# Gated channel attention on 8 cores: loads and stores in turns of 4 MB on one DMA queue, and each right half scaled during its own image

**Trace summary.** How to read it: one execution, slowest core, us unless ns; L and a number is a source line. 1 busy time by engine, 2 the same in 40 slices (tenths; PEclk the granted TensorE clock), 3 DMA queues, 4 the chain that set the end, 5 groups by cost and what they waited for, 6 DMA issues and landing times.

```text
span 205.4 us, 1209 instructions; the slowest of 8 cores (200.1 to 205.4 us)
## 1 busy us (share of the span) xinstructions
PE 152.5 (74%) x352; PEld 72.7 (35%) x352; DVE 71.0 (35%) x81; ACT 73.0 (36%) x89; POOL 4.4 (2%) x11
## 2 busy tenths in 40 slices
PE   0002539999999999999999999999999999600000
PEld 0000424444644544464445445444544454100000
DVE  1093010323223429522322873043249295200000
ACT  0085397764300099951007996300393000000000
POOL 8000000000000000000000000000000000000000
PEclk9999999988888888888888888888888888855555
DMA  4899999999999999999999999999999999999994
GB/s 117 194 303 319 367 341 329 360 345 333 327 357 335 341 325 399 380 360 306 217 348 297 313 309 278 370 399 353 359 353 338 346 351 351 345 356 358 327 410 165
DMA packets 6613, 67.17 MB, mean 327 GB/s; under 512 B 720, under 2 KB 720, under 8 KB 1744
## 3 DMA queue, kind: packets, MB, share of 16 engines
q1 hardware_dynamic: 6464, 67.11, 96.9%
q10 hardware_dynamic: 144, 0.01, 0.0%
HBM read 33.56 MB, written 33.55 MB: 327 GB/s over the span
## 4 chain that ended last, share of the span: by engine, by line
PE 44%; DMA 35%; ACT 3%; DVE 2%; issue 2%; SPq 1%; DVEq 0%; ACTq 0%
PE att L355 40%; DMA img<-x 22%; DMA out<-img 13%; ACT sum_junk L205 2%; PE z_left L329 2%; PE z_left L324 1%; DVE img L277 1%; PE z_right L345 1%; PE z_left L337 1%; SPq L143 1%; ACT prob L217 0%; DVE left_rep L258 0%; DVE prob L270 0%; ACT tanh_q L212 0%; DVE half_q L263 0%
## 5 line engine op out<-in xcount | busy, mean ns | idle before, releaser
L355 PE MATMUL att<-img,prob 128*128 128x512 f32 x256 | 137.8, 705 | 1.0 <-DVE prob L270 1.0
L355 PEld LDWEIGHTS att<-img,prob 128*128 128x128 f32 x256 | 56.3, 224 | 72.1 <-issue 72.1
L277 DVE SCALAR_TENSOR_TENSOR img<-att,img 128x1024 f32<-128x1024 f32 x32 | 39.1, 1223 | 80.3 <-PE att L355 80.3
L205 ACT ACTIVATE sum_junk<-img 128x2048 bf16<-128x2048 f32 x32 | 61.1, 1909 | 9.8 <-DMA img<-x 8.0
L324 PE MATMUL z_left<-band_q,left_rep 128*128 128x256 f32 x16 | 6.3, 508 | 21.9 <-DVE left_rep L258 21.9
L223 ACT ACTIVATE gain<-z_right,half_bias 128x2 f32<-128x2 f32 x4 | 1.0, 262 | 58.3 <-PE z_right L345 58.3
L292 DVE TENSOR_SCALAR img<-img,gain 128x4096 f32<-128x4096 f32 x8 | 18.5, 2350 | 0.4
L324 PEld LDWEIGHTS z_left<-band_q,left_rep 128*128 128x128 f32 x16 | 3.6, 244 | 25.0 <-issue 24.9
L212 ACT ACTIVATE tanh_q<-z_left,half_bias 128x258 f32<-128x258 f32 x4 | 1.9, 477 | 12.9 <-PE z_left L329 12.9
L205 ACT ACTIVATION_READ_ACCUMULATOR sum_junk<-img 128x1 f32 x32 | 6.0, 187 | 0.0
L329 PEld LDWEIGHTS z_left<-left_rep,band_q 128*128 128x128 f32 x32 | 5.7, 251 | 0.4
(11 more groups left out here) (15 smaller groups left out, 11.1 us busy)
## 6 DMA issues: line engine op xcount, KB each, us to landing
img<-x SPq DMA_DIRECT2D x14, 2048.0 KB, 33.7
out<-img SPq DMA_DIRECT2D x14, 2048.0 KB, 27.2
img<-x SPq DMA_DIRECT2D x4, 1024.0 KB, 13.6
out<-img SPq DMA_DIRECT2D x4, 1024.0 KB, 27.9
taps<-conv ACTq DMA_DIRECT2D x1, 6.0 KB, 9.0
```

The source lines that it names most:

```text
L205: nc.scalar.activation(sum_junk[:, :], img[:, n % SLOTS, FIRST_TILE[side] + t, s * SUM:(s + 1) * SUM], ACT.Copy, accum_out=into[:, t, s:s ...
L277: nc.vector.scalar_tensor_tensor(xl, att[:, (n * G + g) % GBUF], 1.0, xl, ALU.add, ALU.mult)\
L355: att_mm = nc.tensor.matmul(att[:, group % GBUF, d, :], prob[:, n % 2, c, d * P:(d + 1) * P], img[:, n % SLOTS, c, g * GC:(g + 1) * GC], s ...
```

**Timings so far.**

- time, median of 3 runs: 207.63 us (207.33 to 207.76)
- span of the profiled execution, slowest core: 205.4 us (cores: 200.1 to 205.4)
- TensorE, matmul: 152.5 us busy (74%)
- VectorE: 71.0 us busy (35%)
- ScalarE: 73.0 us busy (36%)
- DMA: 67.17 MB, 327 GB/s over the span, q1 at 96.9% of 16 engines
- HBM: 33.56 MB read, 33.55 MB written

**Computes.**

```python
N, C, H, W = 32, 512, 64, 64                 # float32
xl, xr = jnp.split(x, 2, axis=1)             # 256 channels each
g = jnp.mean(xl, axis=(2, 3)).reshape(N, 1, Ch)
q = sigmoid(conv1d(g, w_q, b_q))[:, 0, :]    # 5 taps, padded
qk = softmax((q[:, :, None] * q[:, None, :]).reshape(N, Ch * Ch)).reshape(N, Ch, Ch)
value = xl.transpose(0, 2, 3, 1).reshape(N, H * W, Ch)
att = jnp.einsum('npc,ncd->ndp', value, qk).reshape(N, Ch, H, W)
x1 = xl * att
gl = jnp.mean(xr, axis=(2, 3)).reshape(N, 1, Ch)
al = sigmoid(conv1d(gl, w_loc, b_loc)).reshape(N, Ch, 1, 1)
x2 = xr * al + xr
out = jnp.concatenate([x1, x2], axis=1) + x
```

**Patch.** The order of the transfers on the queue becomes: two whole images in; then right 0 out, left 2 in, left 0 out, right 2 in; then left 3 in, right 1 out, left 1 out, right 3 in; then stores alone. A load of a half waits only for the stores of that half of its slot. ScalarE sums the halves in the order left 0, right 0, left 1, right 1, and so on. The convolution and the scaling of a right half are done in the middle of the same image (at group 3; at group 5 in the last image), where before they were done at group 1 of the next one. Of the last image's left half, two of the four pieces are stored ahead of the right half.

```diff
-    RIGHT_CONV_AT = 1
+    RIGHT_CONV_AT = 3
     LEFT_CONV_AT = 5
...
-    HALVES = [(0, "left")]
-    for n in range(1, SLOTS):
-        HALVES += [(n, "left"), (n - 1, "right")]
-    HALVES += [(SLOTS - 1, "right")]
-    for n in range(SLOTS, N):
-        HALVES += [(n, "left"), (n, "right")]
+    HALVES = [(n, side) for n in range(N) for side in ("left", "right")]
...
+    def right_conv_at(n):
+
+        return LEFT_CONV_AT if n == N - 1 else RIGHT_CONV_AT
...
-            for n, side in HALVES[:2 * SLOTS]:
-                if (n, side) == (SLOTS - 1, "left"):
-                    sp.wait_ge(band_step, 2 * K)
-                load(n, side)
-
-            for n in range(N):
-                if n == N - 1:
-                    store_right(n)
-                    store_left(n)
-                    continue
-                store_left(n)
-                store_right(n)
-                if n + SLOTS < N:
-                    for stored in left_stored[n]:
-                        sp.wait_ge(stored, 16)
-                    load(n + SLOTS, "left")
-                    for stored in right_stored[n]:
-                        sp.wait_ge(stored, 16)
-                    load(n + SLOTS, "right")
+            load(0, "left")
+            load(0, "right")
+            load(1, "left")
+            load(1, "right")
+            store_right(0)
+            sp.wait_ge(band_step, 2 * K)
+            load(2, "left")
+            store_left(0)
+            load(2, "right")
+            for n in range(SLOTS, N):
+                slot_free(left_stored[n - SLOTS])
+                load(n, "left")
+                store_right(n - SLOTS + 1)
+                store_left(n - SLOTS + 1)
+                slot_free(right_stored[n - SLOTS])
+                load(n, "right")
+            store_right(N - 2)
+            store_left(N - 2)
+            store_left(N - 1, 0, 2)
+            store_right(N - 1)
+            store_left(N - 1, 2)
...
             for n in range(N):
-                if n > 0:
-                    gain_tanh(n - 1)
-                for half in HALVES:
-                    if half in ((n, "right"), (n + 1, "left")):
-                        sums(*half)
+                sums(n, "right")
+                gain_tanh(n)
                 if n + 1 < N:
+                    sums(n + 1, "left")
                     queries(n + 1)
-            gain_tanh(N - 1)
...
                 for g in range(G):
-                    if g == RIGHT_CONV_AT and n > 0:
-                        right_conv(n - 1)
-                    if g == LEFT_CONV_AT:
-                        if last:
-                            right_conv(n)
-                        else:
-                            left_conv(n + 1)
+                    if g == right_conv_at(n):
+                        right_conv(n)
+                    if g == LEFT_CONV_AT and not last:
+                        left_conv(n + 1)
```

More of the change, by code:

```diff
@@ L143, in load, with store_left @@
                         sp.dma_start(img[:, n % SLOTS, tile, lo:hi], x_t[n, tile, :, lo:hi]).then_inc(done, 16)
-            def store_left(n):
-                for (lo, hi), stored in zip(left_pieces(n), left_stored[n]):
+            def store_left(n, first=0, last=None):
+                for (lo, hi), stored in list(zip(left_pieces(n), left_stored[n]))[first:last]:
                     sp.wait_ge(left_done, n * G + hi // GC)
@@ L153, in store_right, with slot_free @@
                     sp.dma_start(out_t[n, T + t], img[:, n % SLOTS, T + t, :]).then_inc(right_stored[n][t], 16)
-            for n, side in HALVES[:2 * SLOTS]:
-                if (n, side) == (SLOTS - 1, "left"):
-                    sp.wait_ge(band_step, 2 * K)
-                load(n, side)
-            for n in range(N):
-                if n == N - 1:
-                    store_right(n)
-                    store_left(n)
-                    continue
-                store_left(n)
-                store_right(n)
-                if n + SLOTS < N:
-                    for stored in left_stored[n]:
-                        sp.wait_ge(stored, 16)
-                    load(n + SLOTS, "left")
-                    for stored in right_stored[n]:
-                        sp.wait_ge(stored, 16)
-                    load(n + SLOTS, "right")
+            def slot_free(stores):
+                for stored in stores:
+                    sp.wait_ge(stored, 16)
+            load(0, "left")
[19 more added lines that the diff above has]
+            store_left(N - 1, 2)
             for n in range(N):
@@ L298, in _ @@
                 last = n == N - 1
-                if n > 0:
-                    right_totals(n - 1)
+                right_at = right_conv_at(n)
                 for g in range(G):
-                    if g == LEFT_CONV_AT - 1:
-                        if last:
-                            right_totals(n)
-                        else:
-                            repeat_sums(n + 1)
+                    if g == right_at - 1:
+                        right_totals(n)
+                    if g == LEFT_CONV_AT - 1 and not last:
+                        repeat_sums(n + 1)
                     if g == TOTAL_AT and not last:
@@ L309, in _ @@
                     product(n, g)
-                    if g == RIGHT_CONV_AT and n > 0:
[L311 to L316, removed]
+                    if g == right_at:
+                        right_half(n)
+                    if g == LEFT_CONV_AT - 1 and not last:
+                        halve_queries(n + 1)
         @block.tensor
```

**After the run.** New time over old: 1.0297, so slower.

The kernel with the change takes 213.7 us (median, 213.24 to 214.25), the kernel before beside it 207.48 us: ratio 1.0297, 95% interval 1.0265 to 1.0328, so 6.2 us slower.

What follows compares the result with a forecast made beforehand. The queue carrying all loads and stores was taken to bound the kernel. From 207.6 us, 0.0 to 1.0 for the gap and 0.6 for the turns were added, giving 208.2 us, range 204.3 to 213.0.

Steps and rivals of the forecast that it cites:

- The bound: Whole kernel: the queue of all loads and stores bounds it, not an engine; transfers busy for 99 to 103%.
- The price of a turn: Queue's turns from stores back to loads, three instead of one: 0.3 us for each of the two more, 0.6 us together.
- The gap ahead of the first stores: Queue after two images are loaded, right stores ready near 52 and 55 us: a gap of 0 to 1 us.
- All compute off the path: Engines: image 2's right half in near 104 us, wanted near 118 us; TensorE's end has 18 us to spare.
- The strongest way to the other side: Mixed loads and stores use the path better: 34 MB at 352 GB/s, about 204.5 us; faster by over 0.2%: 0.34.

**Why the prediction was wrong.**

**What decided the time.** The kernel is bound by its one queue of transfers, and the new order of the transfers moves the same bytes at a lower rate. With every engine idle and only the transfers left, the old order took 205.7 us and the new one 210.8 us: 5.1 us of the 6.2 us that the change costs (207.5 to 213.7 us). The rate is lost behind each return from stores to loads: 8 us at 227, 267 and 246 GB/s in the new order, once 8 us at 221 GB/s in the old one, where loads alone ran at 337 GB/s. The change makes three such returns out of one. With no return at all, all loads first and then all stores, the same bytes took 202.7 us. So 202.7, 205.7 and 210.8 us for zero, one and three returns, 2.5 to 3 us for each if all is put down to them. The bytes loaded behind the first store grow with the returns (0, 8 and 16 MB), and how the cost is shared between the two isn't shown.

**The bound: right.** The forecast said that transfers and not an engine bound the kernel. The DMA share stayed at 0.99 to 1.02 in every 20 us from 60 to 160 us of the changed kernel, and transfers alone in the old order were only 0.5% faster than the whole kernel before.

The Trainium skill, page "HBM Reference", section "Specifications (TRN2)", gives about 358 GB/s for a core while both cores of a pair stream. The runs agree for stores alone (353 and 351 GB/s), are lower for loads alone (337 and 336 GB/s), and are above it for 8 us at the first step from loads to stores (395 and 399 GB/s).

**The price of a turn: the step that failed.** The forecast read 2.3 us from the one turn of the kernel before, then wrote "the other cores lost less there, and with blocks half as large I count 0.3 us for each of the two turns more". That put 0.6 us where the transfers alone showed 5.1 us. The 2.3 us was near the truth (about 3 us, against a run without any turn), and neither reason for cutting it held.

The other cores did move more from 80 to 140 us, 332 to 342 GB/s where core 0 moved 329. But that window also held the fast stretches on both sides of the slow one, and it was these that set the cores apart: 362 to 382 GB/s from 75 to 95 us and 360 to 391 GB/s from 126 to 145 us. The slow stretch between them ran at 291 to 298 GB/s on all eight cores. Two of them (us, engines, clock, DMA share, GB/s), core 0 first, then core 5:

```profile
95.00:126.00 31.00, 31.00 (x70) 14.05 (x69) 14.05 (x14) 15.73 (x16) 0.00 (x0) 0.81 1.00 291
95.00:126.00 31.00, 31.00 (x70) 13.91 (x68) 14.07 (x16) 16.17 (x17) 0.00 (x0) 0.81 1.00 296
```

The first fast stretch comes without any turn back as well: the run with no return had 381 and 368 GB/s there and no fall behind it. So it can't be set against the slow loads that a return brings.

Nor did the price halve with the block. The two returns more cost 2.5 us each, against about 3 us for the one with 8 MB on both sides, and their falls were nearly as deep (227, 267 and 246 GB/s against 221). The blocks weren't all half as large either: one of the three returns is followed by 8 MB of loads, and another comes behind 8 MB of stores. Last, the sum took the lower end of its own gap: 207.6 + 0.0 to 1.0 + 0.6 is 208.2 to 209.2 us.

**The gap ahead of the first stores: right.** It was put at 0 to 1 us, with the right stores ready near 52 and 55 us. They were issued from 52.3 us on, and the stretch from 40 to 60 us ran at 358 GB/s and a DMA share of 1.00: no gap.

**All compute off the path: wrong, by about 1 us.** VectorE now scales the right half just ahead of the repeated left sums that TensorE's next convolution wants. TensorE waited longer for those sums, before (core 0) and after (core 3):

```profile
PE z_left L324 <- DVE left_rep L258: 21.9, 3, 17.4
PE z_left L323 <- DVE left_rep L262: 29.1, 5, 16.9
```

Its matmuls also took longer, 158.9 us in all instead of 152.5 us. Behind the stops the granted clock fell to 0.50 (core 3: from 100 to 104 us and from 140 to 144 us), where core 0 of the kernel before had 0.81 from 40 us to the end of its multiplications. The 7.2 us of waiting and the 6.4 us of matmuls add up to the 13.6 us by which the last product came later (191.5 instead of 177.9 us). With this compute and the old turns of the queue the kernel took 1.0 us longer than before (ratio 1.0046, so 0.3 to 1.6 us), since the queue of its slowest core ran dry for a few microseconds between 180 and 190 us. In the changed kernel core 0 shows it too (us, engines, clock, DMA share, GB/s):

```profile
180.00:188.00 8.00, 8.00 (x16) 3.33 (x15) 4.80 (x4) 0.00 (x0) 0.00 (x0) 0.81 0.49 196
```

The DMA engines are half idle there, waiting for the last right half. Cores 2, 5 and 7 had the same gap, and these four ended first, at 205.9 to 209.3 us. The other four had none and ended at 210.4 to 212.3 us. So the late compute held up cores that had moved their bytes soonest, and the rate held up those that count. The two parts, 5.1 and 1.0 us, come to 6.1 of the 6.2 us, but the slowest core had no gap, so no run shows what its last 1 us comes from.

**The strongest way to the other side** was that loads and stores in flight together use the path better than either alone, and 204.5 us. Part of what it builds on is there: with transfers alone, 8 us at 395 to 399 GB/s at the first step to stores, and 366 to 386 GB/s at the later ones. But the order with more such steps was slower by 5.1 us: the returns lost more than the steps brought. Alternating more finely didn't help: with turns of 2 MB the transfers alone took 213.9 us, 3.1 us more than in the new order.

**The range** ended at 213.0 us, 0.7 us short. With 5.1 us in place of 0.6 us for the turns, the sum would be 212.7 us, inside it.

**What to carry to other kernels.**

Where the transfers bound a kernel that runs on all cores, order them in few long runs of one direction. Loading as far ahead as memory allows and storing late was worth 2.5 to 3 us here for each return from stores to loads that it saved, and it also left fewer bytes to load behind the first store. To price such a return from a trace, leave out the fast step to stores ahead of it, which comes without a return too. With transfers alone in the old order, 12.3 million bytes moved from 96 us (the start of the slow loads) to 136 us (the end of the next fast stretch). At the rates of either direction alone (the 8.4 million bytes of two halves loaded at 337 GB/s, and 3.9 million stored at 353 GB/s) that is 36.0 us, so this estimate gives 4.0 us; with the fast step from 76 us on counted in, it gives 2.8 us. The runs gave 3.0 us by their medians and 3.7 us between the two profiled executions. A copy kernel with the same order of transfers and no compute shows that price in one run, and a compute stage that stays "off the path" by slack still has to be checked against the moment when the queue runs dry.

**What the hardware showed that was not expected.**

- The step from loads to stores is fast: 381 to 399 GB/s for 8 us at the first one with transfers alone, with 4 us at 418 to 430 on the eight cores of the kernel before, above either direction alone (337 and 353 GB/s).
- The return is slow out of proportion: 221 to 267 GB/s for 8 us at a DMA share of 0.99 to 1.01, and the loads that follow keep to 313 to 315 GB/s for 20 us and more, where the first loads had 337 to 339.
- The price of a return isn't fixed: eight returns at 2 MB cost 8.2 us over one at 8 MB, about 1.2 us for each of the seven more, and three at 4 and 8 MB cost 5.1 us over it, about 2.5 us for each of the two more.
- A core ran faster while its neighbour waited. From 180 to 188 us of the changed kernel, one core in each of the pairs 0 and 1, 2 and 3, 4 and 5, 6 and 7 was short of work (DMA share 0.36 to 0.60), and the other moved 388 to 418 GB/s of stores, where stores ran at 351 to 353 GB/s with transfers alone.

How much of the price goes with the returns and how much with the bytes that are loaded behind one (8 MB in the old order, 16 MB in the new ones, at a rate 22 to 26 GB/s below the first loads) wasn't separated. It matters for the price. An estimate of 3.1 us for each 8 MB loaded behind the first store and 0.6 us for each return gives 3.7, 8.1 and 11.2 us over the run without a return, for one, three and eight returns; measured were 3.0, 8.1 and 11.2 us. A run with one return and 16 MB loaded behind it would tell. Nor was it shown where the rate is lost, in the memory or in the DMA engines: all eight cores turn nearly at once, and a kernel in which half of them load while the others store wasn't tried.

The Trainium skill, page "DMA: Bandwidth & Descriptors", section "Where 436 GB/s comes from", puts the ceiling of the 16 ports into SBUF at 435 GB/s. The fast stretches of the kernel before, 418 to 430 GB/s over the 4 us from 80 us on, stay below it. Core 0 of the changed kernel shows 444 GB/s over 4 us (120 to 124 us), at a DMA share of 1.04. A share above 1 means that the view counts some of a neighbouring stretch there, and with the 4 us on either side the rate is 417 to 423 GB/s, so this doesn't show the ceiling passed.
